# The stretch ahead of the first scan reordered, and both attentions with their biases in the products

### What is the reference?

```python
xz = gn(x) @ in_proj_w.T;  xh, z = split(xz)
xc = silu(conv3x3_depthwise(xh) + conv_b)
xs = [xc, xc transposed, and both reversed]            # 4 paths, 96 channels, 256 tokens
dts, Bs, Cs = split(xs @ x_proj_w)                     # ranks 12, 16, 16
dts = softplus(dts @ dt_projs_w + dt_projs_b)
h = h * exp(dts * As) + (dts * xs) * Bs;  y = sum(h * Cs) + Ds * xs    # scan over tokens
x = x + (norm(sum of paths y) * silu(z)) @ out_proj_w.T
t = x + causal_attention(ln(x))                        # 12 heads of 16, with biases
h = ln(ln(t), ln1);  t2 = ln(t) + attention(h)         # 12 heads of 16, with biases
t3 = t2 + gelu(t2 @ w1 + b1) @ w2 + b2
out = t + t3 + sum over the top 2 of 4 experts of gate * expert(ln(t3, ln2))
```

### What was edited?

Ahead of the scan: ScalarE builds slot matrices 0 and 1, GpSimd 2 and 3. The tanh of the convolution stands ahead of the copy and tanh of the gate z. The input projection waits for each normed half by itself. Three runs of filler products get shorter. The second softplus block's sum goes from VectorE to ScalarE, its delta from VectorE to GpSimd, its delta times x to VectorE behind the first group's multiplications by B, and its high and low parts behind the first scans. The last group's fourth path is multiplied on VectorE alone.

In both attentions: a row of ones beside the turned features and a bias row in the weights replace the biases added in the copies. VectorE copies the keys of quads 0 and 2, ScalarE the other projections and the values. The own tokens' features come from the turned ones by masked scales instead of two further products. Contexts of quads 0 and 1 are packed into one matrix, so that two output products replace three. The order of TensorE's work in the attentions is new and common to both.

```diff
@@ -466,12 +473,12 @@
...
                                  stop=True).then_inc(gn_sums, 1)
-                keep_busy(29)
-                pe.wait_ge(xg_done, 2)
-                halves(dk[0:INNER, 1, 0:TOKENS], lambda c: w_in[:, c, 0:INNER],
-                       lambda c: xg[:, c, :]).then_inc(xh_done, 1)
+                keep_busy(22)
+                for c in range(2):
+                    pe.wait_ge(xg_done, c + 1)
+                    mm = nc.tensor.matmul(dk[0:INNER, 1, 0:TOKENS], w_in[:, c, 0:INNER], xg[:, c, :], start=(c == 0),
+                                          stop=(c == 1))
+                mm.then_inc(xh_done, 1)
                 def gates_input(tl):
...
@@ -495,9 +502,7 @@
...
                 mm.then_inc(wc_psum, 1)
-                keep_busy(25)
+                keep_busy(20)
                 pe.wait_ge(wc_done, 1)
...
@@ -528,7 +533,7 @@
...
                 states_rows(0).then_inc(bc_done, 1)
-                keep_busy(24)
+                keep_busy(10)
                 def spread_rows(bank, parts, g, s, k):
@@ -659,30 +664,23 @@
-                    if l == 1:
-                        pe.wait_ge(own_done, 1)
-                        for c in range(2):
-                            for tl in range(TILES):
-                                mm = nc.tensor.matmul(banks[0:HALF, 4 + c, 0:TILE], h_tok[:, tl, HALF * c:HALF * (c + 1)],
-                                                      own_ident[:, tl, :], start=(tl == 0), stop=(tl == TILES - 1))
-                        mm.then_inc(own_turned, 1)
                     pe.wait_ge(loads[f"w_qkv{l}"], 16)
@@ -723,119 +720,99 @@
+                    def quad_context(g):
+                        for tile in range(queries // TILE):
+                            if g == QUADS - 1:
+                                pe.wait_ge(p_done[l], 2 * g + tile + 1)
+                            mm = context(g, tile)
                         mm.then_inc(av_done[l], 1)
...
+                    pe.wait_ge(ones_set, 1)
+                    pe.wait_ge(hT_done[l], 2)
+                    project(0, 1)
+                    if l == 1:
                         pe.wait_ge(own_T_done, 2)
+                    project(0, 0)
+                    project(1, 0)
+                    pe.wait_ge(k_copied[l], 1)
+                    pe.wait_ge(qk_copied[l], 1)
+                    max_scores(0)
+                    project(1, 1)
+                    project(2, 0)
+                    pe.wait_ge(qk_copied[l], 3)
+                    hide_pair_if(3, maskq)
+                    pe.wait_ge(top_done[l], 1)
+                    hide_pair_if(0, maskq)
+                    turn_maxima(0)
+                    hide_if(3, maskk)
+                    max_scores(1)
+                    pe.wait_ge(qk_copied[l], 4)
+                    hide_pair_if(2, maskk)
+                    pe.wait_ge(q_shifted[l], 1)
+                    hide_if(2, maskk)
+                    exp_scores(0)
+                    pe.wait_ge(top_done[l], 3)
+                    project(2, 1)
+                    pe.wait_ge(p_done[l], 1)
+                    hide_pair_if(1, maskq)
+                    pe.wait_ge(top_done[l], 4)
+                    hide_pair_if(0, maskq)
+                    turn_maxima(1)
+                    pe.wait_ge(k_copied[l], 2)
+                    max_scores(2)
+                    hide_if(7, maskk)
+                    pe.wait_ge(p_done[l], 2)
+                    hide_pair_if(2, maskk)
+                    pe.wait_ge(q_shifted[l], 2)
+                    hide_if(6, maskk)
+                    exp_scores(1)
+                    pe.wait_ge(top_done[l], 5)
+                    values(0)
+                    turn_maxima(2)
+                    hide_pair_if(1, maskk)
+                    values(1)
+                    pe.wait_ge(p_done[l], 3)
+                    hide_pair_if(2, maskk)
+                    pe.wait_ge(q_shifted[l], 3)
+                    exp_scores(2)
+                    pe.wait_ge(v_copied[l], 1)
+                    quad_context(0)
+                    pe.wait_ge(p_done[l], 4)
+                    quad_context(1)
+                    quad_context(2)
+                    pe.wait_ge(loads[f"w_o{l}"], 16)
+                    keep_busy(4, banks[:, 4, 0:TILE])
+                    pe.wait_ge(ctx_done[l], 1)
+                    for tl in range(queries // TILE):
+                        project_context(0, tl)
+                    keep_busy(8, banks[:, 4, 0:TILE])
+                    pe.wait_ge(ctx_done[l], 2)
+                    for tl in range(queries // TILE):
+                        project_context(1, tl).then_inc(proj_done[l], 1)
+                    keep_busy((54, 8)[l], banks[:, 4, 0:TILE])
@@ -1026,11 +1005,9 @@
...
                 softplus_rest(0)
-                softplus_sum(1)
                 delta_of(0)
...
@@ -1041,12 +1018,10 @@
...
                 softplus_rest(1)
-                delta_of(1)
                 for buf in decays:
...
                 nc.vector.memset(late_decays[:, TOKENS - 1::TOKENS], 0.0).then_inc(reset_done, 1)
-                delta_x_of(1)
                 dve.wait_ge(bc_copied, 1)
@@ -1057,10 +1032,17 @@
...
                                             ALU.mult).then_inc(bmul_done, 1)
-                    dve.wait_ge(x_copied, g + 1)
-                    path = slice(2 * TOKENS, 3 * TOKENS)
-                    nc.vector.tensor_tensor(second[:, 0:TOKENS], late[:, 0:TOKENS], B_rows[:, path],
+                    if g < GROUPS - 1:
+                        dve.wait_ge(x_copied, g + 1)
+                        path = slice(2 * TOKENS, 3 * TOKENS)
+                    else:
+                        dve.wait_ge(spread_late_done, g + 1)
+                        path = slice(2 * TOKENS, 4 * TOKENS)
+                    wide = path.stop - path.start
+                    nc.vector.tensor_tensor(second[:, 0:wide], late[:, 0:wide], B_rows[:, path],
                                             ALU.mult).then_inc(bmul_done, 1)
+                    if g == 0:
+                        delta_x_of(1)
                     if g >= HELD:
...
@@ -1068,12 +1050,19 @@
...
                     dve.wait_ge(bmul_done, 2 * g + 2)
-                    dve.wait_ge(side_done, g + 1)
+                    if g < GROUPS - 1:
+                        dve.wait_ge(side_done, g + 1)
                     dve.wait_ge(decay_done, 2 * g + 2)
...
                                                  ALU.add).then_inc(scan_done, 1)
+                    if g == 0:
+                        part = DELTA_BLOCKS[1]
+                        dve.wait_ge(high_done, 4)
+                        nc.vector.tensor_tensor(delta_x_parts[:, 1, part], delta_x[:, part],
+                                                delta_x_parts[:, 0, part].bitcast(F32),
+                                                ALU.subtract).then_inc(parts_of_block, 1)
                 g = GROUPS - 1
...
@@ -1116,15 +1105,26 @@
-                    if l == 1:
-                        dve.wait_ge(own_turned, 1)
-                        nc.vector.tensor_scalar(hT_own[:, 0, :], banks[0:HALF, 4, 0:TILE], h_g[:, 0:1], h_b[:, 0:1],
-                                                ALU.mult, ALU.add).then_inc(own_T_done, 1)
+                        nc.vector.tensor_scalar(hT[0:HALF, 0, :], h_psum(0), h_g[0:HALF, 0:1], h_b[0:HALF, 0:1],
+                                                ALU.mult, ALU.add).then_inc(hT_done[l], 1)
+                        dve.wait_ge(own_done, 1)
+                        link(nc.vector.tensor_scalar(own_part[:, 0, :], h_psum(0)[:, 0:TILE], own_g[0:HALF, 0, 0:1],
+                                                     h_b[0:HALF, 0:1], ALU.mult, ALU.add))
+                        for c in range(2):
+                            if c == 1:
+                                dve.wait_ge(own_part_done, 1)
+                            nc.vector.scalar_tensor_tensor(out=hT_own[0:HALF, c, :], in0=h_psum(c)[:, TILE:TOKENS],
+                                                           scalar=own_g[0:HALF, 1, c:c + 1], in1=own_part[:, c, :],
+                                                           op0=ALU.mult, op1=ALU.add).then_inc(own_T_done, 1)
+                    def copy_keys(g, nth):
+                        dve.wait_ge(qk_done[l], nth)
+                        nc.vector.tensor_copy(kT[:, g, :], qk_bank(l, g, 1)).then_inc(k_copied[l], 1)
+                    copy_keys(0, 1)
@@ -1145,55 +1145,49 @@
...
                         now = qT[:, g, 0:queries]
-                        nc.vector.tensor_tensor(now, now, turned(l), ALU.add).then_inc(q_shifted[l], 1)
-                    def copy_values():
-                        dve.wait_ge(loads["rows_of"], 16)
-                        dve.wait_ge(v_aug_set, 1)
-                        dve.wait_ge(v_done[l], 1)
-                        nc.vector.tensor_tensor(
-                            v_aug[:, :, :, 0:HEAD], v_psum.rearrange("p t (h d) -> p t h d", d=HEAD),
```

(159 more changed lines are left out.)

207 lines of the change are left out of this document (62 added, 145 removed).

### What did one profiled run look like?

The page is one execution under the profiler, slowest core; times in us unless marked ns, Lnnn a source line. Parts: engine busy times, 40 slices in busy tenths (PEclk is TensorE's granted clock), DMA queues, the critical chain, the costliest instruction groups (busy, mean ns, idle before and its releaser), DMA issues.

```text
span 149.2 us, 3668 instructions; the slowest of 8 cores (147.3 to 149.2 us)
## 1 busy us (share of the span) xinstructions
PE 136.6 (92%) x1527; PEld 115.6 (77%) x1527; DVE 89.5 (60%) x201; ACT 62.9 (42%) x148; POOL 64.0 (43%) x73
## 2 busy tenths in 40 slices
PE   7899999788878888999999999799999899999993
PEld 7878689677656776788878888687867689799992
DVE  2547698999999999935507475764565503150211
ACT  3009968765665556611132544004348031053440
POOL 0260556699999999931520000037400101119300
PEclk9999999999999999999999999999999999999999
DMA  4899999999500000000000000000000000000000
GB/s 121 178 281 246 215 266 409 365 299 326 214 0 4 2 0 4 0 4 0 0 4 0 0 4 4 0 2 0 4 0 4 0 0 4 0 0 4 0 0 26
DMA packets 2186, 11.16 MB, mean 75 GB/s; under 512 B 397, under 2 KB 878, under 8 KB 1914
## 3 DMA queue, kind: packets, MB, share of 16 engines
q1 hardware_dynamic: 2170, 10.94, 25.1%
HBM read 10.84 MB, written 0.10 MB: 73 GB/s over the span
## 4 chain that ended last, share of the span: by engine, by line
PE 49%; DVE 29%; issue 7%; DMA 6%; ACT 4%; SPq 2%; POOL 1%; DVEq 0%
PE banks L459 8%; DVE states L1074 8%; PE banks L888 7%; PE banks L454 6%; PE banks L696 6%; DMA consts<-consts_dram 6%; PE banks L865 5%; DVE banks L1058 4%; PE banks L875 3%; DVE states L1068 3%; PE banks L734 2%; DVE dxB L1062 2%; ACT slot_store L1281 2%; PE banks L726 2%; SPq L444 2%
## 5 line engine op out<-in xcount | busy, mean ns | idle before, releaser
L537 PEld LDWEIGHTS banks<-parts,slot_store 128*128 128x128 f32 x192 | 23.7, 190 | 9.7 <-issue 9.6
L537 PE MATMUL banks<-parts,slot_store 128*128 128x256 f32 x192 | 25.8, 287 | 5.2 <-DVE dxB L1062 5.1
L454 PE MATMUL banks<-warm 128*128 128x128 bf16 x416 | 29.6, 233 | 1.0 <-DVE warm L932 1.0
L454 PEld LDWEIGHTS banks<-warm 128*128 128x128 bf16 x416 | 27.2, 106 | 3.3 <-issue 1.8
L1517 POOL TENSOR_TENSOR states<-states,C_rows 128x1024 f32<-128x1024 f32 x11 | 26.3, 2389 | 0.4
L1463 POOL TENSOR_TENSOR norm_rstd<-norm_var,half 128x2 f32<-128x2 f32 (+1 forms) x5 | 3.6, 720 | 37.0 <-DVE norm_var L928 37.0
L1139 DVE TENSOR_REDUCE slot_store<-banks 128x2 fp32r<-128x512 f32 (+1 forms) x18 | 9.9, 598 | 10.7 <-PE banks L696 10.7
L1068 DVE TENSOR_TENSOR_SCAN states<-sp_three,banks 128x512 f32<-128x512 f32 x12 | 14.6, 1215 | 0.6 <-ACT sp_three L1366 0.6
L1074 DVE TENSOR_TENSOR_SCAN states<-banks,dxB 128x512 f32<-128x512 f32 x12 | 14.4, 1204 | 0.0
L1366 ACT ACTIVATE sp_three<-banks,a_neg 128x255 f32<-128x255 f32 x24 | 10.1, 471 | 5.7 <-PE banks L537 5.7
L1498 POOL TENSOR_TENSOR dxB<-dxB,B_rows 128x256 f32<-128x256 f32 x12 | 8.9, 742 | 4.0 <-ACT dxB L1335 4.0
(11 more groups left out here) (207 smaller groups left out, 220.8 us busy)
## 6 DMA issues: line engine op xcount, KB each, us to landing
w_up<-w_up_dram SPq DMA_DIRECT2D x1, 2880.0 KB, 24.5
w_dn<-w_dn_dram SPq DMA_DIRECT2D x1, 2880.0 KB, 31.9
w_qkv<-w_qkv_dram SPq DMA_DIRECT2D x2, 720.0 KB, 16.3
rows_of<-rows_of_dram SPq DMA_DIRECT2D x1, 770.0 KB, 12.2
w_o<-w_o_dram SPq DMA_DIRECT2D x2, 288.0 KB, 16.3
consts<-consts_dram SPq DMA_DIRECT2D x1, 474.0 KB, 8.2
second<-second_dram SPq DMA_DIRECT2D x1, 459.0 KB, 7.5
b_ex<-b_ex_dram SPq DMA_DIRECT2D x1, 384.0 KB, 32.2
```

The lines of the kernel that those rows point to most:

```text
L454: nc.tensor.matmul(where, warm[:, :], warm[:, :], start=True, stop=True, skip_group_check=True)
L537: mm = nc.tensor.matmul(banks[:, bank, TOKENS * (k % 2):TOKENS * (k % 2 + 1)], slot_rows[:, s, q, :], parts[:, level, blocks(b, b + 1)], s ...
```

### How fast was the old version?

| what | before |
|---|---|
| time, median of 3 runs | 150.52 us (150.34 to 150.56) |
| the profiled execution's own time | 150.99 us |
| its span on the slowest core, core 5 | 149.2 us |
| spans of the eight cores | 147.3 to 149.2 us |
| busy: PE, DVE, ACT, POOL | 136.6, 89.5, 62.9, 64.0 us |
| chain that ended last, by engine | PE 49%, DVE 29%, issue 7%, DMA 6%, ACT 4% |
| first scan starts | 25.69 us |
| granted TensorE clock | 1.000 on core 5 |

### Did it help?

Faster: a run takes 1.1% less time than it did.

| what | before | after |
|---|---|---|
| time, median | 150.43 us (4 executions) | 148.95 us (4 executions, 148.28 to 150.98) |
| ratio after to before, 95% interval | | 0.9887 (0.9852 to 0.9923) |
| the profiled execution's own time | 150.99 us | 149.03 us |
| its span on the slowest core | 149.2 us (core 5) | 147.2 us (core 1) |
| spans of the eight cores | 147.3 to 149.2 us | 145.5 to 147.2 us |

The kernel became 1.1% faster, about 1.7 us by the ratio, against 3.6 us forecast (2.4%), and it lies just above the range.

What follows compares the result with a forecast made beforehand. Where the change acts, chains of short dependent steps were taken to bound the kernel, not one engine's total. Start 1.4, first attention 1.3 and second attention 0.9 sum to 3.6 us: 150.5 to 146.9 us, range 145.4 to 148.7.

Steps and rivals of the forecast that it cites:

- The reordered start: Up to and around the first scan pair: scan about 2.1 us earlier, 0.7 us given back, 1.4 us net.
- The sum forecast: Whole kernel: 1.4 + 1.3 + 0.9 = 3.6 us less, from 150.5 to 146.9 us.
- the lead at the first scan: Start to first scan: about 2.1 us earlier, from 25.69 to 23.6 us.
- the part of it given back: Around the first scan pair: the second block's product and subtraction now there give back 0.7 us.
- the second attention: Ahead of its residual: one output product remains of two and the last context is half as wide, 0.9 us less.
- the first attention: First context transpose to residual, 6.07 us: fewer, narrower normalisations and turns, values' copy in ScalarE's idle time, 1.3 us less.
- the tanh behind it: Convolution's tanh, at 14.44 us before: some 1.4 us earlier, with ScalarE free at about 12.8 us.
- the one product and the one subtraction: Second softplus block's steps that now stand around the first scan pair, so 0.7 us is given back.
- The convolution 0.7 us earlier: First stretch: seven of 29 fillers go, input projection starts on the first normed half; together an estimated 0.7 us.
- The tanh's wait behind four slot matrices: First stretch: convolution summed at 13.77, tanh only at 14.44 us; with two matrices ScalarE is free at about 12.8.
- the key copies on VectorE: First attention: an extra copy may cost some tenths; slower case if they delay every row maximum, about 151.5 us; slower 0.04.
- The way to slower that was named: Thinned fillers leave TensorE gaps, its granted clock falls, later products take twice as long: about 151.5 us; slower 0.04.

### Why was the prediction wrong on the size and right on the side?

The main cause of the measured outcome: the attentions gain about 1.7 us on every core (24.60 to 23.22 us and 18.35 to 18.05 us), and that is most of the 2.01 us between the slowest cores of the two profiled executions. With the attentions alone changed the kernel took 149.16 us, with the whole change 148.95 us, which the noise does not tell apart, and before 150.43 us. The reordered start, forecast at 1.4 us net, leaves about 0.3 us of its lead.

The sum forecast, 3.6 us, is 1.59 us more than these 2.01 us, and three of its terms were mis-sized: the lead at the first scan (0.57 us too high), the part of it given back (0.40 us too low) and the second attention (0.60 us too high). The rest nearly cancels: 0.10 us lost over the later scan groups, 0.08 us more in the first attention.

**The start.** The forecast was a first scan 2.1 us earlier, 0.7 us of it given back. The lead was 1.53 us between the slowest cores (25.69 to 24.16 us). What is missing is the convolution, which was to come 0.7 us earlier and came no earlier: the tanh behind it gained 0.64 us (14.44 to 13.80 us) and not 1.4. From the tanh to the first scan the way got 0.89 us shorter (11.25 to 10.36 us). Of the lead 1.10 us went back before the second scan group: its first scan followed the first group's by 4.29 us in place of 3.19 us. With the second softplus block put back where it had been the spacing was 3.17 us again, and the second group started between 0.08 us sooner and 0.45 us later than in the full change. The prediction counted the one product and the one subtraction that now stand around the first scans, and the subtraction did take 0.77 us between the groups. It missed that the late product (delta times x) holds the PSUM banks that C is computed into, and that ScalarE copies C ahead of the second group's decays, for which VectorE then idles 0.35 us more. This product ran at 23.51 us before and at 23.56 us after, so the second group, which hangs on it, came only 0.43 us earlier (28.88 to 28.45 us). The chain is read from the traces; no run moved the copy of C alone.

**The convolution 0.7 us earlier.** This was expected of fewer filler products and an earlier start of the input projection. On the slowest cores it came 0 us earlier: summed from 13.35 us both times. On five others, whose first products ran at the faster of two paces both times (see the end), it came 0.03 to 0.28 us earlier. On the slowest cores its padded input came 0.46 us sooner (10.38 to 9.92 us) and the first tap and the four after it took 0.45 us longer, as GpSimd builds its slot matrices beside them (0.55 and 2.34 us, in place of 0.41 and 2.03). With GpSimd's matrices held until the convolution is summed, the four took 2.03 us on all eight cores. The Trainium skill, "SBUF — State Buffer", section "SBUF: two separate sides", says that VectorE and GpSimd share one pair of SBUF ports by an exclusive lock, for which an instruction of VectorE with two SBUF inputs and one of GpSimd that reads SBUF contend, and that the loser blocks until the other's whole instruction is done. The four taps are such instructions, and the trace agrees that they are slowed; it does not show the block for a whole instruction: beside GpSimd's two of some 1.6 us each, three of core 1's four taps kept 0.49 us and one took 0.81 us. Holding GpSimd back is no lever here: with the matrices later, steps behind the convolution were slowed instead, and from the padded input to the first scan it took 14.25 to 14.27 us on seven cores, against 14.03 to 14.37 us on the eight of the full change.

**Which core ends last.** The tanh's wait behind four slot matrices was real, but it hangs on when the constants land, 9.7 to 11.6 us on the eight cores before. On core 6, where they landed at 9.71, the tanh waited for nothing even before (convolution summed from 12.13, tanh at 12.59), and the normed input of the first attention came at 70.78 us before and 70.77 us after. On core 0 (10.96) it came at 71.98 and 71.15 us. On the same five cores of the faster pace the second scan group came 0.09 to 1.27 us earlier, least on core 6 and most on core 4, where the tanh had waited longest, 1.5 us. So the reorder takes away the loss from late constants and little else, and the slowest core after is one that is late for another reason, the pace of its first products (see the end).

**The first attention.** Forecast 1.3 us, measured 1.38, by the mechanism named: from the first context transpose to the residual 6.07 us became 4.66 us, and scores and projections kept their length (18.53 and 18.56 us), so the key copies on VectorE delayed nothing that counts. One thing is open: with the start changed and the attentions left alone, that tail took 5.69 us, 0.38 us less than before with the same instructions, as VectorE waited 0.39 us ahead of the residual in place of 0.77 us. The kernel after waits 0.75 us there, as the kernel before does, so between these two the 1.38 us stands; why the one kernel waits less no run tells.

**The second attention.** Forecast 0.9 us, measured 0.30. The one product and the narrower normalisation did what was forecast: from the last context's first transpose to the residual 2.64 us became 1.77 us, 0.87 us less. But that transpose came later, 16.28 us in place of 15.71 us behind the attention's normed input, although the context was ready sooner (15.50 in place of 15.64 us): it waits 0.78 us until VectorE has finished quad 1. With that quad's normalisation left out the attention took 17.38 us in place of 18.06, 0.68 us less. The step missed is the wait: VectorE now does three normalisations in a row, is full from the first, and is not free when the last context arrives. Whether projecting the last keys earlier would help too was not measured.

**The fillers.** The way to slower that was named, thinned filler products whose gaps let TensorE's granted clock fall, did not come about: the granted clock over the span is 1.000 on the slowest core of both kernels.

### What carries over to other kernels?

A lead at a meeting point counts only after the work that was pushed behind it has been followed through: ask which buffer the deferred step still reads, who overwrites it, and what stands behind that in the next engine's queue. Read the time of a multi-core kernel from the core that ends last and ask why it is that one; a wait that is long on most cores may be short there. When the last of several equal tasks is made smaller, look whether its engine is free when its input arrives.

### What did the runs show of the hardware?

**Weights of 97 rows.** The bias row makes the projection weights 97 partitions. In the kernel after, SyncE's issues behind them stand still:

```profile
5.04 0.38 SPq L451 DMA_DIRECT2D w_qkv<-w_qkv_dram  x1
5.46 12.05 SPq L451 DMA_DIRECT2D w_o<-w_o_dram  x1
17.55 0.38 SPq L451 DMA_DIRECT2D w_qkv<-w_qkv_dram  x1
17.98 30.04 SPq L451 DMA_DIRECT2D w_o<-w_o_dram  x1
```

Busy time of the engines of core 1 of the kernel after and core 5 of the kernel before in the stretch from 20 to 44 us; the last two columns are the DMA engines' busy share and GB/s:

```profile
20.00:44.00 24.00, 20.35 (x171) 16.61 (x169) 22.85 (x35) 16.53 (x40) 19.57 (x15) 1.00 0.07 28
```

```profile
20.00:44.00 24.00, 21.00 (x184) 17.78 (x186) 23.24 (x36) 16.79 (x40) 19.96 (x18) 1.00 0.82 280
```

The share falls from 0.82 to 0.07, about one engine of 16, and the rate from 280 to 28 GB/s. With the start alone changed, and weights of 96 rows, the share is 0.81; with the attentions alone changed, and weights of 97 rows, it is 0.07. The Trainium skill, "DMA: Bandwidth & Descriptors", section "Why a DMA increments its semaphore by 16 and not by 1", says that a transfer is spread over the largest number of engines up to 16 that divides its slowest dimension on both sides. For 97 that is one, and the share agrees. It cost nothing here: the only waits for a DMA in the trace are those for the input and the constants, and the large weights, issued from 48.06 us, landed some 42 us later at most, and the MLP that needs them starts at about 118 us.

**TensorE at half its pace on some cores.** Some cores do the first fillers and the input projection at about half the pace of others. Timelines of core 1 and core 7 of the kernel before:

```profile
5.49 3.25 PE L454 MATMUL banks<-warm 128*128 128x128 bf16 x29
8.54 1.73 PE L459 MATMUL banks<-xg,first 96*96 96x256 f32 x4
```

```profile
5.13 1.78 PE L454 MATMUL banks<-warm 128*128 128x128 bf16 x29
7.80 1.10 PE L459 MATMUL banks<-xg,first 96*96 96x256 f32 x4 [0.90 <-DVE xg L953]
```

A filler takes 0.112 us on one and 0.061 us on the other, 1.8 times as long, near the ratio of the two clock levels, 1.2 and 2.4 GHz, though the granted clock in the rows of that stretch is 1.00 on both. The padded input comes at 10.30 and 8.95 us. Before, cores 1 and 5 were such cores; after, cores 1 and 7, which end last. With the attentions alone changed, so with the start of before, no core was (the padded input stands at 9.18 us or sooner on all eight), so it does not come from the reordered start. What decides it no run here tells.
